# Vision tower on one core: order of ScalarE, TensorE and DMA work in the mixing turns and in the tokenizing turns

**Profile.** One profiled execution on the slowest core, in us unless ns is written; L12 is line 12 of the kernel. 1 busy time (PEld: TensorE's weight loads), 2 busy tenths in 40 slices (PEclk: granted clock), 3 DMA queues, 4 the chain that ended last, 5 costly groups with the idle time before them and its releaser, 6 DMA issues. The chain is left out here.

```text
span 2055.5 us, 37720 instructions
## 1 busy us (share of the span) xinstructions
PE 1694.8 (82%) x11654; PEld 1467.6 (71%) x11654; DVE 1350.4 (66%) x3606; ACT 795.7 (39%) x2078; POOL 452.2 (22%) x611
## 2 busy tenths in 40 slices
PE   5777856999993798988988989889887539997999
PEld 3555746999992686776767867668675438886998
DVE  4664565666653677867867867677764457765687
ACT  1223325544532543635626536355361233331111
POOL 1221023343421120210202202012000225542333
PEclk8787856999996797998988978879888559998999
DMA  5440122342211120110211201112011413332222
GB/s 164 174 157 5 52 90 100 97 131 87 90 43 42 34 52 19 39 45 28 43 31 35 51 19 39 38 29 49 25 24 38 148 32 105 113 106 58 63 71 65
DMA packets 125445, 135.04 MB, mean 66 GB/s; under 512 B 56496, under 2 KB 106200, under 8 KB 124180
## 3 DMA queue, kind: packets, MB, share of 16 engines
q1 hardware_dynamic: 91036, 62.11, 11.0%
q0 software_dynamic: 23168, 51.22, 8.6%
q10 hardware_dynamic: 11170, 20.85, 2.8%
HBM read 81.70 MB, written 40.18 MB: 59 GB/s over the span
## 5 line engine op out<-in xcount | busy, mean ns | idle before, releaser
L1756 DVE SCALAR_TENSOR_TENSOR mx_xs<-mx_padded,mx_taps,mx_xs 128x228 f32<-128x228 f32 x594 | 233.4, 448 | 20.3 <-ACT mx_xs L1612 17.6
L1932 PE MATMUL mx_ps_fm<-mx_att_block,mx_vals 114*64 114x114 f32 x1408 | 166.1, 391 | 57.8 <-DMA mx_att_block<-mx_att 57.8
L1272 PE MATMUL x_ps_up<-x_rowsT_hi,x_up_hi 128*128 128x256 f32 (+1 forms) x668 | 195.3, 292 | 10.8 <-issue 5.7
L1272 PE MATMUL x_ps_up<-x_rowsT_lo,x_up_hi 128*128 128x256 f32 (+1 forms) x668 | 190.7, 286 | 0.0
L1272 PE MATMUL x_ps_up<-x_rowsT_hi,x_up_lo 128*128 128x256 f32 (+1 forms) x668 | 190.3, 285 | 0.0
L1932 PEld LDWEIGHTS mx_ps_fm<-mx_att_block,mx_vals 114*64 114x64 f32 x1408 | 115.4, 160 | 93.3 <-DMA mx_att_block<-mx_att 50.7
L1941 PE MATMUL mx_ps_out<-w_out,mx_zs 128*114 128x256 f32 x704 | 176.2, 394 | 3.8 <-DVE mx_zs L1830 3.8
L1631 ACT ACTIVATE mx_y<-mx_zs 128x456 f32<-128x456 f32 x88 | 51.5, 585 | 330.1 <-DVE mx_zs L1830 330.1
L1552 POOL TENSOR_TENSOR mx_mark<-mx_mark 1x1 f32<-1x1 f32 x11 | 2.7, 242 | 726.7 <-DVE mx_index L1652 640.9
L1941 PEld LDWEIGHTS mx_ps_out<-w_out,mx_zs 128*114 128x114 f32 x704 | 119.2, 179 | 56.6 <-issue 27.8
L1283 PE MATMUL x_ps_down<-x_down_hi,x_inner_hi 128*128 128x256 f32 (+1 forms) x518 | 153.0, 295 | 4.5 <-DVE x_inner_lo L1226 2.8
(11 more groups left out here) (337 smaller groups left out, 4882.4 us busy)
## 6 DMA issues: line engine op xcount, KB each, us to landing
expert_rows<-x_result SPq DMA_DIRECT2D x48, 256.0 KB, 2.3
mx_att_block<-mx_att SPq DMA_DIRECT2D x264, 45.1 KB
expert_rows<-tk_zeros ACTq DMA_DIRECT2D x9, 1024.0 KB
tk_patches<-in_patches SPq DMA_DIRECT2D x22, 342.0 KB
x_up_raw<-in_w_in POOLq DMA_DIRECT2D x7, 1024.0 KB
x_down_raw<-in_w_out POOLq DMA_DIRECT2D x7, 1024.0 KB
normed_rows<-r_normed_half SPq DMA_DIRECT2D x22, 228.0 KB
lam_rows<-mx_level_parts SPq DMA_DIRECT2D x22, 228.0 KB
```

Source lines behind the costliest of these rows:

```text
L1272: ins = pe.matmul(out, wt[p][:, u, k, m * 128:m * 128 + w], xt[:, k, :], start=(k == 0 and c == 0), stop=(k == KE - 1 and c == 2))
L1756: v.scalar_tensor_tensor(dst, padded[:, n % RING, :, c:c + SEQ], taps[:, n, c:c + 1], dst, ALU.mult, ALU.add).then_inc(conv_step if c < TA ...
L1932: ins = pe.matmul(ps_fm[g % 2][low * HD:(low + 1) * HD, m * G2 + h * R:m * G2 + (h + 1) * R], vals[:, g % 2, h, n, :], att_block[:, g % 2, ...
```

**Old kernel.**

| | value |
|---|---|
| time, median of 3 runs (range) | 2054.22 us (2053.1 to 2060.42) |
| profiled execution: time, span | 2057.21 us, 2055.5 us |
| busy in the span: PE, DVE, ACT, POOL | 1694.8, 1350.4, 795.7, 452.2 us |
| a mixing turn (916.0 to 996.6): PE, DVE, ACT busy; granted clock | 69.9, 61.4, 39.8 us; 0.92 |
| granted clock, 954.2 to 960.0; 960.0 to 994.0 | 0.50; 0.92 |
| DVE idle before it weighs the first decay chunk (945.99), for ACT | 0.29 us |
| one exponential, 114x384 on ACT | 0.49 us |
| chunk loads on SyncE's queue, issued at | 105.30, 118.67 us |
| matmuls before `front` of the next turn: last start; `front` starts | 939.42; 941.47 us |

**Task.**

```python
# tokenizing, for each image
z = _layernorm(patches, ln1_g, ln1_b)                 # [b, 36, 768]
z = jnp.einsum('bnp,pe->bne', z, W_proj) + b_proj     # [b, 36, 256]
z = _layernorm(z, ln2_g, ln2_b)
...
# mixing: 32 heads of 64 channels, state 128, sequence T = 38
zxbcdtdl = hidden_states @ in_proj_w.T + in_proj_b
...
xBC = silu(sum((xp[:, i:i + T, :] * conv_w[:, i] for i in range(K))))   # K = 4
x, Bm, Cm = ...                                       # of xBC
dt = softplus(dt + dt_bias); v = x * dt[..., None]
g = -jnp.exp(A_log)[None, None, :] * dt
gc = jnp.cumsum(g, axis=1).transpose(0, 2, 1)
decay = jnp.exp(where(causal, gc[:, :, :, None] - gc[:, :, None, :], -inf))
lam_ts = jnp.take_along_axis(lam, level_map, axis=3)
att = qk * decay * lam_ts                             # qk = Cm Bm, the same for all heads
y = jnp.einsum('bhts,bshp->bthp', att, v) + x * D
yz = y * silu(z)
y = yz * rsqrt(mean(yz * yz) + EPS) * norm_w
return y @ out_proj_w.T + out_proj_b
```

**Change tried.** In tokenizing, SyncE issues the patches of turn c + 2 ahead of the wait for the low parts and of the weight chunk's load; ScalarE takes the chunk's high part between its two square roots, and VectorE the low part after the moments and the first half of the transposed copies. In mixing, TensorE does the first decay chunk ahead of `front` of the next turn, and the query-key product behind the second chunk; ScalarE's Silus of the last two convolution tiles come behind the five exponentials, and only group 7's transpose waits for them; and `att_block` of groups 0 and 1 is written by ScalarE, six multiplications by a column of the mask `block_of` over all 114 rows, where the three DMAs were. Groups 2 to 7 keep their DMAs.

```diff
--- before.py
+++ after.py
@@ -202,12 +202,12 @@
                     sp.dma_start(patches[:, half, :], io["patches"][2 * i + half]).then_inc(patches_loaded[half], 16)
 
             load_patches(0)
+            load_patches(1)
             with sp.Fori(0, SPLITS) as c:
-                load_patches(c + 1)
+                load_patches(c + 2)
 
                 sp.wait_ge(low_done, c + 1)
                 sp.dma_start(raw[:, :, :], io["in_proj"].rearrange("(k p) (c n) -> c p k n", p=128, n=COLS)[c]).then_inc(raw_loaded, 16)
-            load_patches(PAIRS - 1)
 
         @block.scalar
         def _(act):
@@ -247,8 +247,11 @@
             act.dma_start(norm[:, :], io["norm_w"]).then_inc(out_loaded, 16)
             act.dma_start(raw_out[:, :, :], io["out_proj"].rearrange("(m p) n -> p m n", p=128)).then_inc(out_loaded, 16)
 
-            def turn(i):
+            def turn(i, split=False):
                 std_of(i + 1, mv, std, 0)
+                if split:
+                    act.wait_ge(raw_loaded, 16 * i)
+                    act.copy(w_hi[:, :, bass.ds((i - 1) * COLS, COLS)], raw[:, :, :]).then_inc(high_done, 1)
                 std_of(i, mv2, std2, 1)
                 turned_high(i + 1)
 
@@ -256,12 +259,10 @@
             whole = SPLITS * 128 * (zeros.shape[1] // E)
             rest = to_clear[whole:].rearrange("(p s) e -> p (s e)", p=128)
             act.dma_start(rest, zeros[:, 0:rest.shape[1]]).then_inc(cleared, 16)
+            turn(0)
             with act.Fori(0, SPLITS) as i:
                 act.dma_start(to_clear[0:whole].rearrange("(c p s) e -> c p (s e)", p=128, c=SPLITS)[i], zeros[:, :]).then_inc(cleared, 16)
-                turn(i)
-                act.wait_ge(raw_loaded, 16 * i + 16)
-                act.copy(w_hi[:, :, bass.ds(i * COLS, COLS)], raw[:, :, :]).then_inc(high_done, 1)
-            turn(PAIRS - 2)
+                turn(i + 1, True)
             act.wait_ge(out_loaded, 32)
             for m in range(Z_TILES):
                 act.activation(w_out[:, m, :], raw_out[:, m, :], ACT.Copy, scale=norm[:, m:m + 1])
@@ -331,12 +332,12 @@
             def turn(i, last, split=False):
                 if not last:
                     front_normed(i + 1)
-                if split:
-                    split_low(i - 1)
                 z_moments(i, 0)
                 z_moments(i, 1)
                 if not last:
                     turned_low(i + 1, 0)
+                if split:
+                    split_low(i - 1)
                 v.wait_ge(z_std_ready, i + 1)
                 step(v.reciprocal(rstd2[:, :], std2[:, :]))
                 z_normalized(i, 0)
@@ -1334,6 +1335,8 @@
             return space.sem(f"mx_{what}")
 
         RING = 4
+        LATE = 2
+        LATE_GROUP = (Z_TILES - LATE) // 2
 
         fm_bias = sb("fm_bias", [128, FM_TILES])
         taps = sb("taps", [128, CONV_TILES, TAPS])
@@ -1354,6 +1357,7 @@
         one = sb("one", [R, 1])
         table = sb("table", [1, 1])
         mark = sb("mark", [1, 2])
+        seq_of = sb("seq_of", [R, R])
 
         index = sb("index", [R, 2, 2], U32)
         gathered = sb("gathered", [R, 2, 2, E])
@@ -1455,6 +1459,7 @@
         vals_ready = sem("vals_ready")
         block_zero = sem("block_zero")
         marked = sem("marked")
+        block_by_act = sem("block_by_act")
         block_ready = [sem(f"block_ready{p}") for p in range(2)]
         y_ps_ready = sem("y_ps_ready")
         y_read = sem("y_read")
@@ -1478,7 +1483,8 @@
                        (dtl_bias[:, :], io["dtl_bias"].partition_broadcast(R)), (dt_bias[:, :], io["dt_bias"].partition_broadcast(R)),
                        (factor[:, HEADS:DTL], io["factor"].partition_broadcast(R)), (a_log[:, :], io["a_log"].partition_broadcast(R)),
                        (out_bias[:, :], io["out_bias"].partition_broadcast(R)),
-                       (causal[:, :], io["causal"]), (odd[:, :], io["odd"])]
+                       (causal[:, :], io["causal"]), (odd[:, :], io["odd"]),
+                       (seq_of[:, :], io["block_of"])]
 
         const_casts = [(level_of[:, :, :], io["level_of"])]
         all_consts = 16 * len(const_loads)
@@ -1498,11 +1504,10 @@
 
             def spread(i, g):
 
-                if g == 0:
+                if g == 2:
                     sp.wait_ge(att_ready, DC * (i + 1) + 2)
-                if g >= 2:
-
-                    sp.wait_ge(y_ps_ready, GROUPS * i + g - 1)
+
+                sp.wait_ge(y_ps_ready, GROUPS * i + g - 1)
                 for b in range(SPT):
                     rows = slice(b * SEQ, (b + 1) * SEQ)
                     sp.dma_start(att_block[rows, g % 2, b], att[rows, g]).then_inc(block_ready[g % 2], 16)
@@ -1512,7 +1517,7 @@
 
                     sp.wait_ge(residual_ready, i + 1)
                     front_load(i + 1)
-                for g in range(GROUPS):
+                for g in range(2, GROUPS):
                     spread(i, g)
                 if not last:
                     store_levels(i + 1)
@@ -1599,10 +1604,13 @@
             def turn(i, last):
 
                 act.activation(table[:, :], one[0:1, :], ACT.Silu)
-                for n in range(CONV_TILES + RING):
+                def silu(n):
+                    act.wait_ge(conv_done, CONV_TILES * i + n + 1)
+                    act.activation(xs[:, n, :], xs[:, n, :], ACT.Silu).then_inc(xs_ready, 1)
+
+                for n in range(CONV_TILES + RING - LATE):
                     if n >= RING:
-                        act.wait_ge(conv_done, CONV_TILES * i + n - RING + 1)
-                        act.activation(xs[:, n - RING, :], xs[:, n - RING, :], ACT.Silu).then_inc(xs_ready, 1)
+                        silu(n - RING)
                     if n < CONV_TILES:
                         q = n if n < 2 else 2 * n - 2
 
@@ -1623,6 +1631,13 @@
 
                         act.wait_ge(att_ready, DC * i + n + 1)
                     act.activation(decay[:, n % 2, 0:cols], ps_decays[n % 2][0:R, 0:cols], ACT.Exp).then_inc(decay_ready, 1)
+                act.wait_ge(att_ready, DC * (i + 1) + 2)
+                for g in range(2):
+                    for b in range(SPT):
+                        ins = act.activation(att_block[:, g, b], att[:, g], ACT.Copy, scale=seq_of[:, b * SEQ:b * SEQ + 1])
+                    ins.then_inc(block_by_act, 1)
+                for n in range(CONV_TILES - LATE, CONV_TILES):
+                    silu(n)
                 if not last:
                     grow(i + 1)
                     log_grown(i + 1)
@@ -1910,6 +1925,8 @@
 
                 if g == 0:
                     pe.wait_ge(decay_ready, DC * (i + 1) + 2)
+                    pe.wait_ge(xs_ready, CONV_TILES * (i + 1) - LATE)
+                if g == LATE_GROUP:
                     pe.wait_ge(xs_ready, CONV_TILES * (i + 1))
                 if g == 1:
                     pe.wait_ge(att_ready, DC * (i + 1) + 2)
@@ -1923,7 +1940,10 @@
 
             def heads(i, g):
                 pe.wait_ge(vals_ready, GROUPS * i + g + 1)
-                pe.wait_ge(block_ready[g % 2], 16 * SPT * (GROUPS // 2 * i + g // 2 + 1))
+                if g < 2:
+                    pe.wait_ge(block_by_act, 2 * i + g + 1)
+                else:
+                    pe.wait_ge(block_ready[g % 2], 16 * SPT * ((GROUPS // 2 - 1) * i + g // 2))
                 if g >= 2:
                     pe.wait_ge(y_read, GROUPS * i + g)
                 for n in range(GROUP):
@@ -1957,6 +1977,14 @@
                                             start=(k == 0 and c == 0), stop=(k == KE - 1 and c == 2))
                 ins.then_inc(dtl_ready, 1)
 
+            def query_keys(i):
+
+                pe.wait_ge(xs_ready, CONV_TILES * i + 2)
+                pe.wait_ge(out_read, i + 1)
+                for h in range(2):
+                    ins = pe.matmul(ps_out[h][0:R, E:E + R], xs[:, 0, h * R:(h + 1) * R], xs[:, 1, h * R:(h + 1) * R], start=True, stop=True)
+                ins.then_inc(qk_ps_ready, 1)
+
             def total(i):
 
                 pe.wait_ge(decay_in_ready, i + 1)
@@ -1970,20 +1998,14 @@
                 for m in range(Z_TILES):
                     project(i, 2 + 2 * m, 2 + m)
                     project(i, 3 + 2 * m, CONV_TILES + m)
-                if not last:
-                    front(i + 1)
-
-                pe.wait_ge(xs_ready, CONV_TILES * i + 2)
-
-                pe.wait_ge(out_read, i + 1)
-                for h in range(2):
-                    ins = pe.matmul(ps_out[h][0:R, E:E + R], xs[:, 0, h * R:(h + 1) * R], xs[:, 1, h * R:(h + 1) * R], start=True, stop=True)
-                ins.then_inc(qk_ps_ready, 1)
-
-                pe.wait_ge(fm_read, FM_TILES * (i + 1) + 4)
                 pe.wait_ge(levels_loaded, 128 * i + 128)
                 for n in range(DC):
                     a, b = CHUNKS[n]
+
+                    if n == 0:
+                        pe.wait_ge(fm_read, FM_TILES * (i + 1) + 2)
+                    if n == 1:
```

(9 more changed lines are left out.)

**Forecast.** It took TensorE's chain as the bound: in mixing nearly full once the first heads start, in tokenizing from projections to normalization. Mixing saves 44 us and tokenizing 14: 2054 - 44 - 14 = 1996 us, 1980 to 2016 in 8 cases of 10.

**Effect.** The kernel after took 1968.89 us (1964.73 to 1970.43), the kernel before 2057.05 us in the same comparison.

The account below looks back on a forecast made before the run.

Parts of the forecast that it names:

- The step that failed: Mixing: the earlier first decay chunk fills a TensorE hole, but VectorE's convolution holds the chain, so it gains 0.3 us a turn.
- The block by ScalarE: Mixing, before the first heads: three ScalarE copies replace the DMA wait, group 0's values set the start, 3.8 us less each turn.
- the bound of 0.49: Mixing: a 304-column ScalarE copy should cost no more than the 0.49 us of the 384-column exponential.
- That nothing more is won behind the first heads: Mixing: group 2's block still comes by DMA and was just in time, so no further gain behind it.
- The late Silus: Mixing: two late Silus and two more table loads fall in ScalarE's slack; with the earlier first chunk, 0.3 us a turn.
- Tokenizing: Patches issued first end VectorE's wait; a little over half of TensorE's 20.8 us of waits goes, 14 us together.
- The way to the other side: Mixing, 34 us behind the heads' start: clock 0.75 instead of 0.92, 85 us lost, about 2081 us; slower by over 0.5%: 0.03.

**Why the prediction was wrong: the early decay chunk was priced at 0.3 us a turn, and it keeps TensorE's clock from falling.**

The kernel went from 2057.05 to 1968.89 us, where 1996 was forecast. The direction was right, and the gain was forecast at two thirds of its size.

**The step that failed: "VectorE's convolution holds the chain there and waited only 0.3 us for ScalarE: 0.3 us".** The forecast priced the first decay chunk's new place, together with the earlier exponential, by the wait at its end, 3 us in all. In the kernel before, TensorE idled 1.8 us between the projections and the transposes for the next turn. In 6 of the 10 turns that prepare a next one its granted clock then fell from 1.0 to 0.50 (2.4 to 1.2 GHz) for most or all of the decays, and in a seventh for a short time. Those six took 83.2 to 86.5 us where the best took 80.6. With TensorE's new order alone the mixing stage took 886.7 us in place of 911.4, 24.7 less; with that order alone taken out of the change it took 19.2 more. With the old order and, in each turn, 15 matmuls in the idle time whose result nobody reads, it took 888.0: more work, and the kernel at 2032.9 us in place of 2060.1. So the clock is the cause, and not that the chunk is done earlier. A term of about 3 us measured 19 to 25.

The Trainium skill, page "TensorE: Matmul & The Clock Gate", section "HAM oscillation — how this bites in real kernels", describes a loop whose waits between bursts of matmuls put TensorE back to half rate each time, and section "Loop structure matters more than you think" says that the loop nest decides on it. The traces agree in kind: behind a hole of 1.8 us two matmuls took 1.05 us in place of 0.64. They differ in that it happened in most turns here and not in every one.

**What hid it.** The forecast read one turn, that of 80.6 us at a granted clock of 0.92, and took it for all 11. The stage's 911.4 us divided by 11 are 82.9 us a turn. The 2.3 us between the two, 25 us over the stage, were in the trace of before, as was the granted clock of each turn, 0.82 to 0.92.

**The block by ScalarE: right in mechanism, a little small in size.** Forecast: the first heads start 3.8 us sooner behind a complete `att`, limited by the values on VectorE. Measured: 2.15 us in place of 5.83, 3.7 less, and the wait that is left is for the values. The six copies took 2.74 us, 0.46 each, under the bound of 0.49. Putting the DMAs back in the kernel after made the mixing stage 43.9 us longer, 3.1 to 3.5 in seven of the turns and 4.6 to 6.1 in the other four. That nothing more is won behind the first heads was slightly wrong: group 1 had waited 0.46 us for its own DMA, a wait that the forecast didn't count, and group 2's matmuls came another 0.6 us closer to group 0's.

**The late Silus: right in size.** Taken out, they cost 3.8 us over the stage in the trace, and the times don't resolve it. The two late Silus and their table loads found slack: in one turn the grown values are ready at 851.54 us and VectorE takes them at 852.78. On the load itself, the page "ScalarE activation tables: per-element evaluation and per-set limits" of the Trainium skill, section "What a function is on this engine", puts two functions of different sets one load of 1283 ns apart; the trace has 1.28 us.

**Tokenizing: right in size by luck.** Forecast: 14 us, because a little over half of TensorE's 20.8 us of waits for the normalization of the projected tokens would go. Measured: 13.6 us in the two traces, and 9.8 us between the means of four traces with either order. But that wait stayed at 20.0 us. VectorE's wait for patches went, as forecast (40.4 to 11.4 us), though a new wait of 18.1 us for the projections took part of its place. On TensorE the time came from two terms that the forecast did not count: its wait for the normalized patches (15.1 to 5.5 us), and its busy time (98.1 to 94.5 us for the same 372 matmuls, at a granted clock of 0.80 in place of 0.76). With the old tokenizing order back in the kernel after, the waits were 41.6, 19.1 and 17.1 us again and the busy time 98.1.

**The way to the other side.** The forecast feared that denser TensorE work would lower its clock, to 0.75 in the 34 us behind the start of the heads. Here it was the other way about: these 34 us ran at 0.96 in one turn after, where one turn before had 0.92, and the mixing turn's clock rose from a range of 0.82 to 0.92 before to one of 0.92 to 0.96 after.

By parts, each taken out of the kernel after alone, the mixing stage grew by 43.9 us without the block by ScalarE, by 19.2 without TensorE's order and by 3.8 without the late Silus. They add up to 66.9 of 74.7 us, as the parts are not independent: TensorE's order gave 24.7 us on the kernel before, and the block and the late Silus together gave 50.0 us with the new order and 55.5 with the old one, where 44 were forecast for the whole stage. So most of the miss is the clock, and the rest, 6 to 12 us, lies with the block and the Silus; how it divides between them isn't shown.

**What to carry to other kernels.**

Ask for length and granted clock of every turn of a loop before one turn is multiplied by their number; turns with the same instructions and other lengths point at something that one turn doesn't show, here a clock that fell in some. An idle stretch of TensorE ahead of a stage in which it works in short bursts can cost more than its own length (here 1.8 us of idle time and turns up to 5.9 us longer), and moving any ready work there is worth trying even when the chain runs through another engine. A strided copy by DMA that a chain waits for, 5.8 us from issue to use here, can be a masked multiplication on an engine that is idle, 1.4 us for three.

**What the runs showed of the hardware.**

- A hole of 1.8 us was enough for the clock to fall behind it in 7 of the 10 turns that prepare a next one, in 6 of them for most or all of the decays, and not in the other 3 with the same instructions. What decides between such turns wasn't tried. With the hole filled the decays kept a clock of 0.86 to 1.00 in these ten turns. In the last turn, which prepares none, it fell in every kernel (0.50 to 0.68 in the decays). With the hole in the changed kernel the turns came in a rhythm of three (76.4, 78.9, 80.2 us).
- 165 matmuls whose result nobody reads made the kernel 1.2% faster.
- The clock falls somewhat later in every kernel: in the stretch 36 to 46 us into a turn, of short bursts between decays and heads, it was 0.50 to 0.67 in nearly all turns of all traces.
- The tokenizing stage ended at places up to 5.7 us apart in traces of the same tokenizing code (the next stage's first load at 170.1 to 175.9 us with the old order), so one pair of traces can miss its gain by as much.
